# Head 0's values moved behind its first maxima, its first row of maxima sent by SP, head 1 packed by DVE

### Which function is being tuned?

```python
h = jnp.maximum(_layernorm(x, axis=-1), 0.0)
adj1 = jnp.maximum(adj, eye)
q = jnp.einsum('nd,hdk->hnk', h, Wqs)      # k, v likewise
scores = jnp.einsum('hqk,hmk->hqm', q, k) * kd ** (-0.5)
scores = scores + 0.01 * eye - 1e16 * (1.0 - adj1)
att = jax.nn.softmax(scores, axis=-1)
x = x + jnp.einsum('hqm,hmk,hko->qo', att, v, Wo)
h = jnp.maximum(_layernorm(x, axis=-1), 0.0)
dis = (adj.sum(axis=1) + 1e-8) ** (-0.5)
x = x + ((dis[:, None] * adj * dis[None, :]) @ h) @ W.T + b
```

### What was edited?

Head 0's `value` job goes behind the eight first maxima, and PE transposes the first four mask tiles in two pairs, before the maxima and before the values. DVE finishes mask tiles 1 and 2 after the first projection, 3 after the second, 4 and 5 after the values. SP, in place of ACT, sends the first row of maxima, between the loads of rows 9 and 10. ACT makes the raw masks 8 and 9 in steps 0 and 1 of the loop, no longer ahead of it. Head 1's packs are made by DVE copies in place of transfers; head 1's first two mask rows are loaded once the tiles that use their buffers are stored and read, and the last row of maxima of head 0 is sent after them.

```diff
--- before.py
+++ after.py
@@ -13,8 +13,9 @@
 
 def aux_stream(heads, tiles):
 
-    stream = [("proj", 0, 0), ("proj", 0, 1), ("value", 0, 0)]
+    stream = [("proj", 0, 0), ("proj", 0, 1)]
     stream += [("max", 0, i) for i in range(2 * FIRST_TILES)]
+    stream.append(("value", 0, 0))
     ahead = len(stream)
     for t in range(FIRST_TILES, tiles):
         stream += [("mask", 0, t), ("max", 0, 2 * t), ("max", 0, 2 * t + 1)]
@@ -94,8 +95,10 @@
 
         return 2 * NUMBER[(kind, h, i)] + 2
 
-    RAW_AT = {STEP[("max", 0, 2 * t + 1)] + 1: t + 6 for t in range(FIRST_TILES, 10)}
-    assert len(RAW_AT) == 6
+    RAW_AT = {0: 8, 1: 9}
+    for t in range(FIRST_TILES, 10):
+        RAW_AT[max(STEP[("max", 0, 2 * t + 1)] + 1, t - 2)] = t + 6
+    assert len(RAW_AT) == 8
 
     def out_step(t):
         return MP + LAG + 1 + 2 * t
@@ -323,7 +326,7 @@
         def send_packs(eng, h, i, par):
 
             cols = slice(i * HALF, (i + 1) * HALF)
-            eng.wait_ge(split_ready, 2 * (h - 1) + i + 1)
+            eng.wait_ge(split_ready, 2 * (h - 2) + i + 1)
             for dst, src in ((kA(par)[0:64, cols], split_hi[64:128, :]), (qA(par)[0:64, cols], split_hi[0:64, :]),
                              (kA(par)[64:128, cols], split_hi[64:128, :]), (qA(par)[64:128, cols], split_lo[0:64, :]),
                              (kB(par)[0:64, cols], split_lo[64:128, :]), (qB(par)[0:64, cols], split_hi[0:64, :])):
@@ -364,6 +367,9 @@
                     sp.wait_ge(aux_done, done("max", h, 2 * t - 3))
                 elif h >= 2:
                     sp.wait_ge(aux_done, done("max", h - 1, 2 * (NT + t) - 3))
+                else:
+                    sp.wait_ge(mask_stored[t + 4], 16 * len(range(t + 4, NT, NM)))
+                    sp.wait_ge(aux_done, done("max", 0, 2 * (t + 10) + 1))
                 sp.dma_start(mask_row[:, t % 2, :], mask_dram[t]).then_inc(mask_loaded[t % 2], 16)
 
             def late_loads():
@@ -378,7 +384,9 @@
             for t in range(NA, 9):
                 load_rows(t)
                 store_mask(t - NA)
-            for t in range(9, 12):
+            load_rows(9)
+            send_crow(sp, 0, 0)
+            for t in range(10, 12):
                 load_rows(t)
             for t in range(12, NT):
                 load_rows(t)
@@ -389,19 +397,15 @@
             send_crow(sp, 0, 2)
             for t in range(14, NT):
                 store_mask(t)
-            send_crow(sp, 0, 3)
-
-            masks_stored(sp)
-            sp.wait_ge(aux_done, done("max", 0, 2 * NT - 1))
-            sp.dma_start(kB(1)[64:65, :], kB(0)[64:65, :]).then_inc(kb_row, 16)
+
             for h in range(1, H):
                 for t in range(2):
                     load_mask(h, t)
                 if h == 1:
-                    for i in range(2):
-                        send_packs(sp, 1, i, 1)
-                else:
-                    send_crow(sp, h - 1, 3)
+                    sp.wait_ge(mask_stored[1], 16 * len(range(1, NT, NM)))
+                    sp.wait_ge(aux_done, done("max", 0, 2 * (NT - 3) + 1))
+                    sp.dma_start(kB(1)[64:65, :], kB(0)[64:65, :]).then_inc(kb_row, 16)
+                send_crow(sp, h - 1, 3)
                 for t in range(2, NT):
                     load_mask(h, t)
                     if t % 4 == 1 and t < NT - 1:
@@ -504,10 +508,8 @@
                 raw_mask(t)
             for t in range(FIRST_TILES):
                 keep_mask_T(t)
-                if t >= 1:
-                    raw_mask(NM + t - 1)
-            send_crow(act, 0, 0)
-            raw_mask(NM + 3)
+                if t < 2:
+                    raw_mask(NM + t)
 
             KEEP_AT = {SLOT[("mask", 0, t)]: t for t in range(FIRST_TILES, NT)}
 
@@ -657,10 +659,10 @@
                 n, par = NUMBER[(kind, h, i)], h % 2
                 if kind == "proj":
 
-                    if i == 1 and h >= 1:
-                        dve.wait_ge(packs_landed[0], PACKS * h)
-                    if i == 0 and h >= 2:
-                        dve.wait_ge(packs_landed[1], PACKS * (h - 1))
+                    if i == 1 and h >= 2:
+                        dve.wait_ge(packs_landed[0], PACKS * (h - 1))
+                    if i == 0 and h >= 3:
+                        dve.wait_ge(packs_landed[1], PACKS * (h - 2))
                     for c in range(2):
                         part = slice(c * QB, (c + 1) * QB)
                         dve.wait_ge(aux_ready, 2 * n + 1 + c)
@@ -672,9 +674,11 @@
                     if i == 0 and h >= 2:
                         dve.wait_ge(scores_ready, (h - 1) * ST)
                     dve.wait_ge(aux_done, 2 * n + 2)
-                    if h >= 1:
+                    if h >= 2:
                         dve.sem_inc(split_ready, 1)
                     else:
+                        if h == 1 and i == 0:
+                            masks_stored(dve)
                         cols = slice(i * HALF, (i + 1) * HALF)
                         v.tensor_copy(kA(par)[0:64, cols], split_hi[64:128, :])
                         v.tensor_copy(kA(par)[64:128, cols], split_hi[64:128, :])
@@ -682,7 +686,7 @@
                         v.tensor_copy(qA(par)[64:128, cols], split_lo[0:64, :])
                         v.tensor_copy(qB(par)[0:64, cols], split_hi[0:64, :])
                         v.tensor_copy(kB(par)[0:64, cols], split_lo[64:128, :]).then_inc(packs_ready, 1)
-                        dve.wait_ge(packs_ready, i + 1)
+                        dve.wait_ge(packs_ready, 2 * h + i + 1)
                 elif kind == "value":
                     vals = values[:, par, :, :]
                     src = aux_flat.rearrange("p (m k) -> p m k", k=KD)
@@ -742,8 +746,8 @@
             finish_mask(0)
             for n, job in enumerate(STREAM[0:FIRST_JOBS]):
                 drain(*job)
-                if n < NM - 1:
-                    finish_mask(n + 1)
+                for k in {0: (1, 2), 1: (3,), FIRST_JOBS - 1: (4, 5)}.get(n, ()):
+                    finish_mask(k)
 
             def evacuate(h, b):
 
@@ -936,11 +940,11 @@
 
                 n, par = NUMBER[(kind, h, i)], h % 2
                 if kind == "max" and i == 0:
-                    if h == 0:
-                        pe.wait_ge(packs_ready, 2)
+                    if h <= 1:
+                        pe.wait_ge(packs_ready, 2 * h + 2)
                     else:
                         for part in range(2):
-                            pe.wait_ge(packs_landed[part], PACKS * h)
+                            pe.wait_ge(packs_landed[part], PACKS * (h - 1))
                 after_mask = n >= 1 and STREAM[n - 1][0] == "mask"
                 def bank(c):
 
@@ -993,8 +997,12 @@
                 last.then_inc(maskT_filled, 1)
 
             for kind, h, i in STREAM[0:FIRST_JOBS]:
-                if kind == "max" and i % 2 == 0:
-                    transpose_mask(i // 2)
+                if kind == "max" and i == 0:
+                    transpose_mask(0)
+                    transpose_mask(1)
+                if kind == "value":
+                    transpose_mask(2)
+                    transpose_mask(3)
                 fill(kind, h, i)
             pe.wait_ge(maskT_act, FIRST_TILES)
 
```

### Where does the old version spend its time?

The page is one execution under the profiler, slowest core; times in us unless marked ns, Lnnn a source line. Parts: engine busy times, 40 slices in busy tenths (PEclk is TensorE's granted clock), DMA queues, the critical chain, the costliest instruction groups (busy, mean ns, idle before and its releaser), DMA issues.

```text
span 927.4 us, 23922 instructions
## 1 busy us (share of the span) xinstructions
PE 845.8 (91%) x10084; PEld 516.9 (56%) x10084; DVE 626.3 (68%) x1595; ACT 615.7 (66%) x617; POOL 455.2 (49%) x226
## 2 busy tenths in 40 slices
PE   2648999699999999999999999999999997987998
PEld 2324556365655565556656655655565655764455
DVE  7756874566677767766777776677667784677512
ACT  5568975477777767766877776677678875763310
POOL 0004565375555555555655565466556566772200
PEclk9779999899999999999999999999999998999999
DMA  9694413333523433433335334333435340000002
GB/s 294 229 347 164 147 69 82 99 119 108 142 95 115 127 104 116 135 111 106 130 119 135 104 125 126 103 115 115 127 104 177 116 137 1 2 2 1 1 23 69
DMA packets 42283, 105.26 MB, mean 113 GB/s; under 512 B 11328, under 2 KB 18368, under 8 KB 40128
## 3 DMA queue, kind: packets, MB, share of 16 engines
q1 hardware_dynamic: 42144, 103.73, 35.3%
q10 hardware_dynamic: 32, 0.00, 0.0%
HBM read 82.18 MB, written 10.49 MB: 100 GB/s over the span
## 4 chain that ended last, share of the span: by engine, by line
PE 69%; DVE 16%; ACT 7%; issue 4%; DMA 3%; SPq 1%; ACTq 0%; POOL 0%; DVEq 0%
PE aux_ps L983 10%; PE scores_ps L1019 9%; PE scores_ps L1018 9%; PE scores_ps L1017 9%; DVE junk L714 6%; PE acc_ps L1040 5%; PE acc_ps L1036 5%; PE acc_ps L1038 5%; PE aux_ps L956 4%; PE aux_ps L966 2%; DVE work L845 2%; PE scores_ps L1124 2%; PE aux_ps L1083 2%; ACT work L525 2%; PE scores_ps L1143 1%
## 5 line engine op out<-in xcount | busy, mean ns | idle before, releaser
L449 POOL TENSOR_TENSOR work<-work 128x1024 f16<-128x1024 f32 x200 | 431.6, 2159 | 383.5 <-ACT work L532 383.4
L714 DVE CUSTOM_DVE_ANT_0 junk<-aux_ps,mask_row 128x512 bf16<-128x512 f32 x464 | 300.8, 687 | 126.3 <-PE aux_ps L983 118.8
L525 ACT ACTIVATE work<-scores_ps 128x1024 f32<-128x1024 f32 x256 | 261.7, 1022 | 182.9 <-PE scores_ps L1019 174.8
L532 ACT ACTIVATE work<-work 128x1024 f16<-128x1024 f32 x256 | 270.5, 1057 | 23.2
L1040 PE MATMUL acc_ps<-values,work 128*128 128x65 f16 x2048 | 221.4, 196 | 0.0
L1036 PE MATMUL acc_ps<-values,work 128*128 128x65 f16 x2048 | 220.4, 193 | 0.0
L1038 PE MATMUL acc_ps<-values,work 128*128 128x64 f16 x2048 | 220.4, 193 | 0.0
L1036 PEld LDWEIGHTS acc_ps<-values,work 128*128 128x128 f16 x2048 | 192.9, 99 | 31.5 <-issue 0.8
L1038 PEld LDWEIGHTS acc_ps<-values,work 128*128 128x128 f16 x2048 | 190.6, 97 | 34.0 <-issue 0.8
L1017 PE MATMUL scores_ps<-packs 128*128 128x512 f16 x512 | 194.6, 380 | 8.4 <-DMA packs<-c_turned 8.4
L1018 PE MATMUL scores_ps<-packs 65*128 65x512 f16 x512 | 195.9, 383 | 0.0
(11 more groups left out here) (131 smaller groups left out, 655.9 us busy)
## 6 DMA issues: line engine op xcount, KB each, us to landing
mask_row<-mask_rows SPq DMA_DIRECT2D x112, 512.0 KB, 3.3
heads_out<-in_adj_dram SPq DMA_DIRECT2D x16, 1024.0 KB, 6.2
packs<-split_hi SPq DMA_DIRECT2D x56, 128.0 KB, 2.3
mask_rows<-packs SPq DMA_DIRECT2D x12, 512.0 KB, 2.9
packs<-split_lo SPq DMA_DIRECT2D x28, 128.0 KB, 2.3
work<-in_x_dram SPq DMA_DIRECT2D x4, 512.0 KB, 5.5
mask_rows<-mask_row SPq DMA_DIRECT2D x4, 512.0 KB, 5.7
packs<-in_x_dram SPq DMA_DIRECT2D x1, 2048.0 KB, 10.9
```

The lines of the kernel that those rows point to most:

```text
L449: g.tensor_tensor(prob_lo(n), prob(n), prob_hi(n), ALU.subtract).then_inc(lo_pool, 1)
L525: a.activation(prob(n), sc_flat(n), ACT.Exp).then_inc(exp_done, 1)
L532: a.activation(prob_hi(n), prob(n), ACT.Copy).then_inc(hi_done, 1)
L714: v.tensor_tensor_reduce(out=junk[:, c * QB:(c + 1) * QB], in0=aux_ps[:, c, :], in1=rows[:, quarter * QB:(quarter + 1) * QB], scale=1.0, s ...
```

### How long did it take before?

| | |
|---|---|
| time, median of 3 runs | 928.04 us (925.55 to 929.46) |
| the profiled execution's own time, and its span | 929.24 us, 927.4 us |
| PE busy | 845.8 us (91%) |
| DVE busy | 626.3 us (68%) |
| ACT busy | 615.7 us (66%) |
| POOL busy | 455.2 us (49%) |
| mean granted clock of TensorE | 0.976 |
| chain that ended last | PE 69%, DVE 16%, ACT 7%, issue 4%, DMA 3% |

### What was predicted before the run?

Steps between and after the two stalls were taken as limited by PE and ACT, so stall changes move the end. Terms +3, +3.5, -5, -2 gave about nothing, shaded to 1.5 us faster: 926.5 us, range 917 to 934.

### Did it help?

Change in run time: +0.69%.

The changed kernel takes 934.61 us (median of 4 runs, 933.02 to 935.83) where the kernel before takes 928.75 us (925.55 to 929.51). The ratio is 1.0069 with a 95% interval of 1.0038 to 1.0099: slower by about 0.7%. The forecast of 926.5 us, range 917 to 934, was wrong, in direction and in range.

What follows compares the result with a forecast made beforehand.

Steps and rivals of the forecast that it cites:

- the loss at 3 us: First stall, head 0's start: row of maxima queues some 8 us behind two stores and two loads, about 3 us lost.
- about 61 us: Head 0's start: when mask tiles 4 and 5 are finished behind the values, after PE's part and DVE's passes.
- Raw masks 8 and 9: Steps 0 and 1 of the loop: two masks of about 2 us each on nearly gapless ACT, 3.5 us lost.
- the second stall: Head 1's start: DVE's 3.80 us wait for packs vanishes, copies cost 2.6 us, maxima begin some 5 us earlier.
- 2 us of clock: Behind head 1's shorter pause: part of the 4 us at clock 0.54 is spared, about 2 us gained.
- +3 + 3.5 - 5 - 2: Whole kernel: late row and raw masks lose, earlier maxima and spared slow clock at head 1 gain; about nothing in sum.
- strongest way to slower: Values at half clock, row landing near 75 us, slow clock kept at head 1: 934 us; slower overall given 0.21.

### Why was the prediction wrong?

The main cause of the slowdown: the transfers of the first row of maxima stand in SP's program behind the stores of mask tiles 4 and 5, whose finishing DVE does only behind the values, and behind the loads of rows 8 and 9. The row was ready at 54.07 us (60.98 us before), but was issued at 64.58 us and landed at 73.47 us, so the first scores, and with them the loop, began 5.4 us later, at 73.60 us. With the two finishings moved into the maxima, and nothing else, the scores began at 59.89 us and the kernel took 923.17 us, faster than the kernel before by 0.5%. With the row alone moved ahead of these stores and loads it took 926.27 us.

Point by point:

- The prediction read this order from the diff and was right about it: values, finishings, two stores and two loads, then the row. It set the loss at 3 us; it was 5.4 us. The estimate of "about 61 us" for the finishing came out at 63.1 us, since PE first turns two mask tiles (3.41 us) and then computes the values (3.03 us). From the first issue (62.4 us) to the row's landing it took some 11 us, not 8; in that time the DMA engines moved 332 GB/s, about 3.7 MB, so part of the rows issued behind the row of maxima went along with the 3.1 MB ahead of it.
- Raw masks 8 and 9, which the change puts into steps 0 and 1 of the loop: set at 3.5 us lost, and the loop's first four steps lost 2.7 us. With the two masks back ahead of the loop 1.8 us of it returned (932.66 us in all). The term was right in kind and too large.
- The step that failed most is the second stall, at the start of head 1: "with 2.6 us of copies, the maxima begin some 5 us earlier", and 2 us of clock besides. DVE's wait for the transfers did vanish, but two of the twelve copies took 2.31 and 2.25 us instead of 0.42, and head 1's first maximum came only 2.8 us sooner behind its first projection. The prediction took the price of a copy from head 0's start, where POOL did nothing; at head 1's start POOL is at work, and the two long copies each ended 0.3 us behind a POOL instruction that had begun before them. With POOL kept idle in those two steps the copies took 0.42 us each, the gain from head 1's first projection to its first maximum was 5.0 us as forecast (17.91 us for 22.96), and the kernel took 931.6 us in place of 934.61. With the copies alone put into the kernel before, the gain was the same 2.8 us and the kernel took 926.15 us.
- The 2 us of clock hardly came either. A pause of 3.96 us on PE was left (7.25 us before), and behind it TensorE's granted clock still fell to its lower level. Over the first 4.5 us of maxima and scores it was 0.53 before and 0.62 now (0.50 is 1.2 GHz, 1.00 is 2.4 GHz):

```profile
170.50:175.00 4.50, 4.50 (x33) 2.43 (x34) 2.44 (x7) 2.08 (x2) 0.00 (x0) 0.53 0.01 2
```

```profile
175.90:180.40 4.50, 4.50 (x34) 2.39 (x35) 2.62 (x8) 2.08 (x2) 0.16 (x1) 0.62 0.00 0
```

  The first maximum is 5.4 us later than before and the exponentials of the steps behind it 4.9 us, so at most some 0.5 us came back here.

With the sizes measured the sum is 5.4 + 2.7 - 2.8 - 0.5 = +4.8 us, and the exponentials of heads 1 and 2 run 4.88 us later; the medians say 5.9 us. The prediction had the right terms with +3 + 3.5 - 5 - 2, shaded that to a small gain, and named the slower end, 934 us, as its "strongest way to slower", with the values at half clock, a row landing near 75 us and a slow clock kept. The late row and the slow clock came nearly so. But the values ran at a granted clock of 0.92 and took 3.03 us (it was the transposes ahead of them that ran at 0.50), and the two long copies stand nowhere in that case: that its 934 us came so near is in part luck.

The change has a use all the same: with the row of maxima sent by ACT again it took 925.24 us; with mask tiles 4 and 5 finished early and the two raw masks ahead of the loop 920.22 us; and with the finishing in the loop moved behind each tile's second maximum and POOL idle beside the copies as well 914.93 us, 1.3% below the kernel before (interval 1.0 to 1.6%).

### What carries over to other kernels?

An engine that issues transfers is a program too: before a small, urgent transfer is given to a queue, read what stands ahead of it there, and when each of those waits ends. Here one wait for a store of 512 KB kept the DMA engines idle for 10 us and held up four transfers of 0.2 KB each that everything waited for. And the price of an operation is taken from a stretch where the same other engines are at work: a copy on DVE cost 0.42 us with POOL idle and 2.3 us beside it.

### What did the runs show of the hardware?

A DVE copy between two f16 tiles in SBUF that starts while POOL is in the middle of an instruction on SBUF doesn't just run more slowly, it waits: the two that started 0.1 and 0.3 us into POOL instructions of 2.13 and 2.29 us both ended 0.3 us after them, and the copies right before and after took 0.42 us. It goes the other way as well. In the changed kernel with POOL idle beside the copies, POOL began an instruction 0.35 us after DVE had begun an operation with two SBUF inputs, and took 2.85 us in place of 2.13:

```profile
167.17 1.22 DVE L849 TENSOR_TENSOR work<-work 128x1024 f16<-128x1024 f32 x1
```

```profile
167.52 2.85 POOL L453 TENSOR_TENSOR work<-work 128x1024 f16<-128x1024 f32 x1 [7.35 <-ACT work L534]
```

The Trainium skill states this in "SBUF — State Buffer", section "Who interferes with whom": the two engines share a pair of ports as an exclusive lock, and whichever comes second is blocked until the first is done. The trace agrees, with these numbers.

A small transfer issued behind large ones lands late. The row of maxima took 6.87 us from its last issue behind 3.1 MB of stores and loads on SP's queue, and at most 1.45 us with nothing ahead. The Trainium skill says in "DMA: Bandwidth & Descriptors", section "Queues, rings and completion order", that each DMA engine takes a ring's descriptors in their order; the 6.87 us are in line with that, but don't show that the order on the one queue is the whole reason. In the kernel before, ACT's own queue carried the row, beside loads on SP's queue, and there too it took 4.58 us:

```profile
63.46 4.58 DMA packs<-c_turned
```
